# Layer 0 of two attention blocks: the low part of the turned tile and of x taken by GpSimd alone, with the token steps spread anew

**Profile.** One profiled execution on the slowest core, in us unless ns is written; L12 is line 12 of the kernel. 1 busy time (PEld: TensorE's weight loads), 2 busy tenths in 40 slices (PEclk: granted clock), 3 DMA queues, 4 the chain that ended last, 5 costly groups with the idle time before them and its releaser, 6 DMA issues.

```text
span 461.0 us, 7592 instructions; the slowest of 8 cores (452.0 to 461.0 us)
## 1 busy us (share of the span) xinstructions
PE 406.4 (88%) x2670; PEld 363.9 (79%) x2670; DVE 395.1 (86%) x624; ACT 293.5 (64%) x537; POOL 218.4 (47%) x145
## 2 busy tenths in 40 slices
PE   5777789899898988998899899899998998999994
PEld 4446679788787977887888889788888997888994
DVE  1499999999999999999999999999969437568872
ACT  2658668667867776787678777677847524344641
POOL 0264664676367638645764665486624401002321
PEclk8578899999999999999999999999999999799999
DMA  6828748845874686568458844774664300024443
GB/s 162 265 50 231 177 92 195 218 115 119 202 205 94 160 205 159 116 155 213 137 109 222 211 100 97 163 186 105 134 188 100 83 1 0 2 46 92 105 98 118
DMA packets 52533, 62.57 MB, mean 136 GB/s; under 512 B 5584, under 2 KB 45648, under 8 KB 52048
## 3 DMA queue, kind: packets, MB, share of 16 engines
q1 hardware_dynamic: 51952, 61.04, 53.7%
q10 hardware_dynamic: 544, 1.05, 0.9%
HBM read 19.60 MB, written 1.05 MB: 45 GB/s over the span
## 4 chain that ended last, share of the span: by engine, by line
DVE 53%; PE 31%; issue 7%; DMA 5%; ACT 2%; SPq 2%; POOL 0%; ACTq 0%; DVEq 0%
DVE turned L824 19%; PE a_ps L338 14%; DVE pexp L812 12%; PE m_ps L338 9%; PE s_ps L338 7%; DVE pt_lo L834 6%; DVE in_lo L799 5%; DVE z L842 3%; DMA x_raw<-x_dram 2%; DMA pt<-turned 2%; DVE kt L799 2%; DVE qs L799 2%; SPq L285 1%; DVE inv_sum L828 1%; DVE neg_max L1014 1%
## 5 line engine op out<-in xcount | busy, mean ns | idle before, releaser
L338 PE MATMUL a_ps<-v,pt_hi 128*128 128x256 f32 x1088 | 206.3, 290 | 34.8 <-DVE pt_lo L834 34.2
L338 PEld LDWEIGHTS a_ps<-v,pt_hi 128*128 128x128 f32 x1088 | 171.2, 193 | 52.6 <-DVE pt_lo L834 51.8
L1069 POOL TENSOR_TENSOR pt_lo<-pt,pt_hi 128x768 fp32r<-128x768 f32 (+2 forms) x72 | 132.7, 1843 | 169.1 <-ACT pt_hi L630 169.1
L338 PE MATMUL a_ps<-v,pt_lo 128*128 128x256 f32 x544 | 155.1, 285 | 0.0
L824 DVE STREAM_TRANSPOSE turned<-pexp 128x1024 f32<-128x1024 f32 x72 | 148.4, 2061 | 6.8 <-ACT pexp L754 3.7
L674 ACT ACTIVATE pexp<-pexp,neg_max 128x1024 f32<-128x1024 f32 x64 | 73.8, 1153 | 69.0 <-DVE neg_max L817 68.7
L338 PEld LDWEIGHTS a_ps<-v,pt_lo 128*128 128x128 f32 x544 | 105.3, 194 | 0.0
L630 ACT ACTIVATE pt_hi<-pt 128x256 fp32r<-128x256 f32 (+3 forms) x144 | 82.3, 619 | 27.1 <-DMA pt<-turned 26.6
L812 DVE CUSTOM_DVE_ANT_0 pexp<-s_ps,fixed 128x1024 f32<-128x1024 f32 x64 | 77.8, 1215 | 6.5 <-PE s_ps L338 6.5
L338 PE MATMUL s_ps<-kt,qs 128*128 128x512 f32 x256 | 71.8, 404 | 2.1 <-ACT kt L630 2.1
L1055 POOL TENSOR_TENSOR tok<-tok,shift 128x512 f32<-128x512 f32 x32 | 42.7, 1347 | 45.2 <-DMA tok<-x_tok_dram 25.9
(11 more groups left out here) (127 smaller groups left out, 416.1 us busy)
## 6 DMA issues: line engine op xcount, KB each, us to landing
pt<-turned SPq DMA_DIRECT2D x288, 128.0 KB, 2.7
tok<-x_tok_dram SPq DMA_DIRECT2D x15, 512.0 KB, 6.1
x_raw<-x_dram SPq DMA_DIRECT2D x14, 512.0 KB, 4.5
kt<-kt SPq DMA_DIRECT2D x7, 512.0 KB, 4.9
x_raw<-x_dram ACTq DMA_DIRECT2D x2, 512.0 KB, 9.8
tok<-qkv_w_dram SPq DMA_DIRECT2D x1, 768.0 KB, 7.2
out_dram<-u SPq DMA_DIRECT2D x3, 256.0 KB, 3.1
fixed<-consts_dram SPq DMA_DIRECT2D x1, 576.0 KB, 14.4
```

The costliest lines, as they stand in the source:

```text
L338: return nc.tensor.matmul(o, a, b, start=start, stop=stop)
L1069: nc.gpsimd.tensor_tensor(by_quadrants(pt_lo, n, part), by_chunks(n, part), by_quadrants(pt_hi, n, part).bitcast(F32), ALU.subtract)\
```

**Timings so far.**

| what | value |
|---|---|
| time, median of 3 runs | 465.5 us (461.27 to 469.31) |
| span of the profiled execution, slowest core | 461.0 us (cores 452.0 to 461.0 us) |
| TensorE (PE) busy | 406.4 us, 88% |
| VectorE (DVE) busy | 395.1 us, 86% |
| ScalarE (ACT) busy | 293.5 us, 64% |
| GpSimd (POOL) busy | 218.4 us, 47% |
| chain that ended last, by engine | DVE 53%, PE 31%, issue 7%, DMA 5% |

**Reference program.**

```python
# x: (8, 256, 32, 32) float32; N = 1024 tokens per image, 64 features for q and k
# layer 0
v = einsum('oc,bcn->bno', Wv, xf)
q = einsum('ic,bcn->bni', Wq, xf)
k = einsum('ic,bcn->bin', Wk, xf)
relation = softmax(einsum('bni,bim->bnm', q, k) / dist, axis=-1)
y = einsum('bnm,bmo->bno', relation, v)          # back to (b, c, h, w)
u = einsum('oc,bchw->bohw', Wu, y)
u_bn = batch_norm(u over b, h, w) * bn_gamma + bn_beta
x = relu(u_bn + x)
# layer 1: group norm, qkv projection, softmax attention, output projection, residual
h = group_norm(x) * w + b
q, k, v = split(qkv_w @ h + qkv_b)
out = x + proj_w @ (softmax(q^T k * C**-0.5) v) + proj_b
```

**Patch.** Who takes the low parts in layer 0, and in which step.

In layer 0 GpSimd takes `pt_lo` for all 8 chunks in one instruction (VectorE took 2 of them), and ScalarE writes `pt_hi` in one instruction where it had two. GpSimd also takes `in_lo` for images 1 to 7, four instructions of 128x512 for each image, which VectorE did. TensorE's `attend` now waits for the whole tile's low part ahead of its first matmul. The steps in which x's low parts are taken, tokens are loaded and shifted, and the semaphores they wait on, are set anew. Layer 1 keeps its division of `pt_lo`.

```diff
--- before.py
+++ after.py
@@ -56,9 +56,14 @@
     return 1 if b == 1 else NT * (b - 1)
 
 
-def pool_from(layer, n):
-
-    return 2 if layer == 0 else 3 if n < NT - 2 else 6
+def pool_from(n):
+
+    return 3 if n < NT - 2 else 6
+
+
+def lo_parts(layer, n):
+
+    return (slice(0, NT),) if layer == 0 else (slice(0, pool_from(n)), slice(pool_from(n), NT))
 
 
 def at_step(table, g):
@@ -71,15 +76,15 @@
 K_DOUBLED = {b: qk_step(b) + 3 for b in range(1, B)}
 
 X_SPLIT = {(b, h): NT * (b - 2) + 3 + h for b in range(2, B) for h in range(2)}
-X_LO_TAKEN = {(b, h, k): h if b == 1 else NT * (b - 2) + 4 + KC * h + k
+X_LO_TAKEN = {(b, h, k): h if b == 1 else NT * (b - 2) + 3 + 3 * h + k
               for b in range(1, B) for h in range(2) for k in range(KC)}
 X_LOAD = {(b, h): (1, 3)[h] if b == 2 else NT * (b - 2) + h for b in range(2, B) for h in range(2)}
-V_SHIFT = {(b, p): NT * (b - 1) + ((4, 5, 6, 7) if b == 1 else (3, 4, 5, 5))[p]
+V_SHIFT = {(b, p): NT * (b - 1) + (4 if b == 1 else 2) + p
            for b in range(1, B) for p in range(NT // 2)}
 V_SPLIT = {(0, 2): 0, (0, 3): 0}
-V_SPLIT |= {(b, p): NT * (b - 1) + 5 + p for b in range(1, B) for p in range(NT // 2)}
+V_SPLIT |= {(b, p): NT * (b - 1) + (6 if b == 1 else 5) + p for b in range(1, B) for p in range(NT // 2)}
 V_LO_TAKEN = {(b, p): step + 1 for (b, p), step in V_SPLIT.items() if b > 0}
-TOK_LOAD = {(b, h): (2, 4)[h] if b == 1 else NT * (b - 1) + 2 + h
+TOK_LOAD = {(b, h): (2, 4)[h] if b == 1 else NT * (b - 1) + 2 * h
             for b in range(1, B) for h in range(2)}
 W0_FOLD = 3
 
@@ -198,16 +203,17 @@
         x_loaded, tok_loaded = sems("x_loaded"), sems("tok_loaded")
         tok0_loaded = sem("tok0_loaded")
         wqk_hi_done, wqk_lo_done = sem("wqk_hi_done"), sem("wqk_lo_done")
-        x_hi_done, x_lo_done = sem("x_hi_done"), sem("x_lo_done")
+        x_hi_done, x_lo_dve, x_lo_pool = sem("x_hi_done"), sem("x_lo_dve"), sem("x_lo_pool")
         k_hi_done, k_lo_done, k0_twice, k_twice, q_hi_done, q_lo_done = (
             sem(s) for s in ("k_hi_done", "k_lo_done", "k0_twice", "k_twice", "q_hi_done",
                              "q_lo_done"))
         mean_set, shift_ps, shift_ready, tok_shifted, v_hi_done, v_lo_done = (
             sem(s) for s in ("mean_set", "shift_ps", "shift_ready", "tok_shifted", "v_hi_done",
                              "v_lo_done"))
-        scores, shifts, exps, blocks_turned, pt_hi_done, pt_lo_dve, pt_lo_pool, inv_sums, values = (
+        scores, shifts, exps, blocks_turned, pt_hi_done, pt_lo_pool, inv_sums, values = (
             sems(s) for s in ("scores", "shifts", "exps", "blocks_turned", "pt_hi_done",
-                              "pt_lo_dve", "pt_lo_pool", "inv_sums", "values"))
+                              "pt_lo_pool", "inv_sums", "values"))
+        pt_lo_dve = sem("pt_lo_dve")
         pt_moved = [[sem(f"pt_moved{block}_{slot}") for slot in range(2)] for block in range(2)]
         scaled = sem("scaled")
         qk_proj, z_hi_done, z_lo_done, ones_set = (
@@ -279,7 +285,8 @@
                 sp.wait_ge(blocks_turned[layer], n + 1)
                 if n >= 2:
 
-                    sp.wait_ge(pt_lo_dve[layer], n - 1)
+                    if layer == 1:
+                        sp.wait_ge(pt_lo_dve, n - 1)
                     sp.wait_ge(pt_lo_pool[layer], n - 1)
                 for i in range(QUADS):
                     sp.dma_start(pt[:, n % 2, i, :, :].rearrange("p a c -> p (a c)"),
@@ -288,7 +295,10 @@
 
             def load_x(b, h):
 
-                sp.wait_ge(x_lo_done, KC * (2 * b + h - 1))
+                if b == 1:
+                    sp.wait_ge(x_lo_dve, KC * (h + 1))
+                else:
+                    sp.wait_ge(x_lo_pool, KC * (2 * (b - 2) + h + 1))
                 sp.dma_start(x_raw[:, :, half(h)], x_v[b, :, :, half(h)]).then_inc(x_loaded[h], 16)
 
             def load_tokens(b, h):
@@ -310,8 +320,7 @@
                 for b, h in at_step(X_LOAD, g):
                     load_x(b, h)
                 for b, h in at_step(TOK_LOAD, g):
-                    if h == 0:
-                        sp.wait_ge(v_lo_done, NT // 2 * b)
+                    sp.wait_ge(v_lo_done, NT // 2 * (b - 1) + NT // 4 * (h + 1))
                     load_tokens(b, h)
 
                 if g == LOAD_W1:
@@ -349,7 +358,10 @@
                 if b >= 1:
                     pe.wait_ge(q_lo_done, 2 * b + h - 1)
                 for k in range(KC):
-                    pe.wait_ge(x_lo_done, KC * (2 * b + h) + k + 1)
+                    if b == 0:
+                        pe.wait_ge(x_lo_dve, KC * h + k + 1)
+                    else:
+                        pe.wait_ge(x_lo_pool, KC * (2 * (b - 1) + h) + k + 1)
                     last = mm3(m_ps[:, h, :], wqk_hi[:, k, :], wqk_lo[:, k, :],
                                in_hi[:, k, half(h)], in_lo[:, k, half(h)], k == 0, k == KC - 1)
                 last.then_inc(qk_proj, 1)
@@ -374,7 +386,10 @@
             def attend(layer, n):
                 t = n % NT
                 slot = n // NT % 2 if layer == 0 else OWN % 2
-                pe.wait_ge(pt_lo_dve[layer], n + 1)
+                if layer == 0:
+                    pe.wait_ge(pt_lo_pool[0], n + 1)
+                else:
+                    pe.wait_ge(pt_lo_dve, n + 1)
                 if layer == 0 and n >= 2:
                     pe.wait_ge(z_lo_done, n - 1)
                 elif layer == 0 and n == 0:
@@ -386,8 +401,8 @@
                 elif layer == 1:
                     pe.wait_ge(added, n - 3)
                 for m in range(NT):
-                    if m == pool_from(layer, n):
-                        pe.wait_ge(pt_lo_pool[layer], n + 1)
+                    if layer == 1 and m == pool_from(n):
+                        pe.wait_ge(pt_lo_pool[1], n + 1)
                     if t == 0 and m % 2 == 0:
                         if layer == 0:
                             pe.wait_ge(v_lo_done, NT // 2 * (n // NT) + m // 2 + 1)
@@ -650,7 +665,7 @@
                 if n >= 2:
                     act.wait_ge(values[layer], n - 1)
                 act.wait_ge(pt_moved[layer][n % 2], moves_before(n) + 16 * QUADS)
-                for part in (slice(0, pool_from(layer, n)), slice(pool_from(layer, n), NT)):
+                for part in lo_parts(layer, n):
                     copy(by_quadrants(pt_hi, n, part), by_chunks(n, part))\
                         .then_inc(pt_hi_done[layer], 1)
 
@@ -828,12 +843,12 @@
                 nc.vector.reciprocal(inv_sum[:, t:t + 1], row_sum[:, t:t + 1])\
                     .then_inc(inv_sums[layer], 1)
 
-            def take_lo(layer, n):
-                dve.wait_ge(pt_hi_done[layer], 2 * n + 1)
-                part = slice(0, pool_from(layer, n))
+            def take_lo(n):
+                dve.wait_ge(pt_hi_done[1], 2 * n + 1)
+                part = lo_parts(1, n)[0]
                 nc.vector.tensor_tensor(by_quadrants(pt_lo, n, part), by_chunks(n, part),
                                         by_quadrants(pt_hi, n, part).bitcast(F32), ALU.subtract)\
-                    .then_inc(pt_lo_dve[layer], 1)
+                    .then_inc(pt_lo_dve, 1)
 
             def take_z_lo(n):
                 t = n % NT
@@ -852,10 +867,10 @@
                 less_hi(qs[INTER:P, b % 2, half(h)], m_ps[0:INTER, h, :],
                         qs[0:INTER, b % 2, half(h)]).then_inc(q_lo_done, 1)
 
-            def split_x_lo(b, h, k):
-                dve.wait_ge(x_hi_done, KC * h + k + 1 if b == 0 else 2 * KC + 2 * (b - 1) + h + 1)
+            def split_x0_lo(h, k):
+                dve.wait_ge(x_hi_done, KC * h + k + 1)
                 less_hi(in_lo[:, k, half(h)], x_raw[:, k, half(h)], in_hi[:, k, half(h)])\
-                    .then_inc(x_lo_done, 1)
+                    .then_inc(x_lo_dve, 1)
 
             def add_gram(b):
                 dve.wait_ge(gram_done, NT * (b + 1))
@@ -890,7 +905,7 @@
             less_hi(wqk_lo[:, :, :], wqk_raw[:, :, :], wqk_hi[:, :, :]).then_inc(wqk_lo_done, 1)
             for h in range(2):
                 for k in range(KC):
-                    split_x_lo(0, h, k)
+                    split_x0_lo(h, k)
             for h in range(2):
                 take_qk_lo(0, h)
             dve.wait_ge(shift_ps, 1)
@@ -900,16 +915,12 @@
                     scale_scores(g)
                 if 1 <= g <= TILES:
                     turn_blocks(0, g - 1)
-                if H_LAG <= g < TILES + H_LAG:
-                    take_lo(0, g - H_LAG)
                 if g == W0_FOLD + 1:
                     split_fold(0)
                 for b in at_step(GRAM_ADDED, g):
                     add_gram(b)
                 for b, h in at_step(QK_LO_TAKEN, g):
                     take_qk_lo(b, h)
-                for b, h, k in at_step(X_LO_TAKEN, g):
-                    split_x_lo(b, h, k)
                 for i in at_step(Z_TAKEN_DVE, g):
                     dve.wait_ge(z_turns, i + 1)
                     nc.vector.tensor_copy(
@@ -1033,7 +1044,7 @@
```

(17 more changed lines are left out.)

**Forecast.** VectorE was taken to bind layer 0, with TensorE waiting for its low part. From 465.5 us, 29 us of wait saved and 11 us given back by GpSimd made 447.5 us, between 438 and 459 us.

**After the run.** New time over old: 0.962, so faster.

The kernel after takes 450.94 us (median of 4 runs, 446.74 to 455.56), the kernel before 466.5 us beside it. The ratio is 0.962, with a 95% interval of 0.955 to 0.969: faster by 3.8%, some 17.7 us of 466.5 (the two medians are 15.6 us apart).

What follows compares the result with a forecast made beforehand.

Steps and rivals of the forecast that it cites:

- That VectorE binds: Layer 0, middle stretches: VectorE is busy 43.1 of 44 us, TensorE 39.1 to 39.3, GpSimd 27.0 to 27.5.
- The wait itself: TensorE's idle time in layer 0, 20.6 us in 220 us: waiting for VectorE's low-part instruction behind the transpose.
- The new floor: Layer 0 after the change: TensorE's 4.65 us of work a step binds, with GpSimd hardly shorter at 4.5 us.
- The gain at best: Layer 0: TensorE's wait of about 0.5 us a step goes, over 58 steps 29 us, giving 437 us.
- The give-back by GpSimd's queue: GpSimd in layer 0: steps with full pt_lo plus two instructions lose 1.5 to 2 us an image, some 12 us.
- VectorE's relief: VectorE in layer 0: pt_lo's 0.68 us and in_lo's 0.48 us leave each step; 3.9 us are left.
- The weakest term: Layer 0: moving in_lo takes 0.48 us a step off VectorE and adds 0.67 us to GpSimd.
- The rival: Layer 0: GpSimd's late pt_lo delays quadrant moves and rounding; 5.3 us a step, about 470 us; slower by over 2%: 0.05.

**Why the prediction was right in its total, and what it had wrong inside.**

The main cause of the gain is that VectorE's busy time in a step of layer 0 (the work for one tile of 128 query rows) fell from 5.11 us, the longest of all engines, to 4.24 us, below TensorE's 4.63; the step fell from 5.22 to 4.83 us. In variants of both kernels the step followed that busy time (us per step over 40 steps of one core at a granted clock of 1.00; the last column is the median span of all cores with a mean granted clock of 0.945 or more, over all executions; no core has a mean of 1.00, as the clock is lower at the start, 0.80 and 0.86 in the first 60 us of the two cores of the first and the seventh row):

| variant | VectorE busy | step | TensorE busy | GpSimd busy | span |
|---|---|---|---|---|---|
| before | 5.11 | 5.22 | 4.74 | 3.15 | 456.1 |
| changed, a transpose of 0.96 us that nobody waits for added on VectorE | 4.99 | 5.06 | 4.73 | 4.12 | 452.7 |
| before, in_lo mostly left out | 4.91 | 5.08 | 4.71 | 3.16 | 446.5 |
| only in_lo moved | 4.90 | 5.07 | 4.67 | 3.63 | 455.4 |
| changed, a transpose of 0.69 us added in the same way | 4.76 | 4.94 | 4.68 | 4.12 | 446.4 |
| only pt_lo moved | 4.69 | 4.88 | 4.70 | 3.74 | 438.1 |
| changed | 4.24 | 4.83 | 4.63 | 4.12 | 442.2 |
| changed, GpSimd's added work left out | 4.21 | 4.63 | 4.57 | 3.13 | 427.8 |

The first six rows are VectorE's busy time plus 0.07 to 0.19 us. (Rows two and three stand beside a before of 456.3 us, and the third starts layer 0 some 4 us earlier than before.) In the first four VectorE is clearly the longest; in the next two TensorE is within 0.1 us of it, and in the last two VectorE has slack. The strongest single number: with a transpose of 0.96 us that nobody waits for put on VectorE in each step, the changed kernel took 462.92 us against 464.95 before (ratio 0.991), where the change alone has 0.962. That kernel keeps pt_lo on GpSimd and the one-piece rounding of pt_hi on ScalarE, so neither of these by itself is what gave most of the gain.

Part of VectorE's time before was waiting, not work. Of the 40 subtractions for pt_lo on one core, the 18 that met no GpSimd instruction took 0.39 to 0.42 us, and the mean of all was 0.67 us; the others ended about 0.3 us behind the end of a GpSimd instruction. So the move also ended a wait that GpSimd's own work had caused.

The total. On cores at full clock in the profiled executions, GpSimd's first pt_lo in layer 0 to its last took 324.3 us before and 305.5 us after (medians), 18.8 us less; the first began 2.2 us later (36.2 and 38.4 us). That leaves 16.6 us, and the median spans of these cores are 456.5 and 440.0 us. The gain a step is not the same everywhere: it was 5.21 - 4.84 = 0.37 us in the 40 middle steps and nothing in the last seven (4.4 us both before and after).

Point by point:

- That VectorE binds, TensorE waiting for the low part that stands behind the transpose, was right: busy 5.11 of 5.22 us. The wait itself was mostly the symptom. Moving only in_lo left that place as it was and still shortened the step from 5.21 to 5.07 us; and taking pt_lo off VectorE while filling VectorE again lost most of the gain. The place has a smaller share, less than 0.1 us a step by an estimate: at a like busy time of VectorE the step was that much longer with pt_lo on it (5.07 at 4.90, against 5.06 at 4.99).
- The new floor was right: TensorE's work of 4.65 us was forecast, and with GpSimd's added work left out the step was 4.63 us. The gain at best was then 5.21 - 4.63 = 0.58 us a step, not the 0.5 us of the forecast.
- The give-back by GpSimd's queue was right in kind and size. Forecast were 11 to 12 us, by 1.5 to 2 us an image, from steps where in_lo joins a full pt_lo; the step is 4.83 us with the queue full and 4.63 without, 0.2 x 58 = 12 us. In the three images within tiles 17 to 40, which hold in_lo, an image took 8 x (4.93 - 4.71) = 1.8 us longer with GpSimd's added work than without it (starts of pt_lo, medians of cores at full clock). TensorE's wait for GpSimd's `pt_lo` over those 40 steps of core 3 is 7.8 us with it and 2.4 without.
- VectorE's relief was sized too high: 3.9 us left were forecast, 4.24 measured. One part is a count: in_lo was taken as four instructions in every 8 steps, 0.48 us, but only 16 fall in the 40 steps, 16 x 0.957 / 40 = 0.38 us, and the rows before had 18 in 50 tiles, 0.34 us. The other part, 5.11 - 0.67 - 0.38 = 4.06 us against 4.24, is that durations of neighbouring instructions can overlap in the records, so that one can free less than its row says: the added transpose of 0.69 us raised busy time from 4.24 to only 4.76. The Trainium skill, "Perfetto Trace Analysis", section "Optimizing Scalar/DVE Operations", says that the profiled latency of a VectorE instruction is longer than its engine time, as the write acknowledgement overlaps with the next instruction; this agrees with the 0.17 us that the added transpose did not cost.
- The weakest term is that of in_lo, 0.48 of the 1.16 us taken off VectorE. It was worth nothing in the total. By the forecast's own figures pt_lo alone brings VectorE to 5.1 - 0.68 = 4.4 us, under TensorE's 4.65, so that in_lo had nothing left to give, and its move costs GpSimd 0.67 us a step; the sum didn't say so. With pt_lo alone moved the kernel took 446.57 us (ratio 0.954, 0.944 to 0.964), no slower than with both; its step was 4.88 us and the whole change's 4.83. With in_lo alone moved it took the time of before (0.995). Two things ate the gain there: GpSimd's added instructions held VectorE's pt_lo up (671 to 822 ns in the mean), and layer 0 started 3 us later.
- That later start was not forecast at all. GpSimd has image 1's in_lo behind image 0's eight token instructions; with in_lo left on VectorE its first `pt_lo` began at 35.2 us, not 39.6 (medians of all cores; before, 36.2). With the whole change but in_lo cut to one column in 512 it began at 36.4 us, so most of the delay is the length of GpSimd's in_lo instructions, not only their place. How the delay runs on to the first `pt_lo` was not followed. The opening of GpSimd's queue on core 3 of the changed kernel, and TensorE's wait there (15 to 60 us):

```profile
17.21 4.99 POOL L1066 TENSOR_TENSOR tok<-tok,shift 128x512 f32<-128x512 f32 x4 [16.76 <-DVE shift L912]
22.17 4.95 POOL L1073 TENSOR_TENSOR v<-tok,v 128x512 fp32r<-128x512 f32 x4
27.08 4.95 POOL L1087 TENSOR_TENSOR in_lo<-x_raw,in_hi 128x512 fp32r<-128x512 f32 x4
...
PE m_ps L347 <- POOL in_lo L1087: 7.3, 1, 7.3
```

- In the same stretch of the kernel before, TensorE's wait for in_lo was one for VectorE, 3.5 us in all on core 0. Over the eight cores it was 3.0 to 5.3 us before and 7.2 to 8.3 us after:

```profile
PE m_ps L338 <- DVE in_lo L799: 3.5, 3, 1.8
```

So the forecast of 447.5 us against 450.94 came from a right limit, a right floor and a right give-back. The overrated relief did no harm, since VectorE ended below TensorE either way. Part of the closeness is luck: the gain at best was forecast 0.08 us a step too small, and the later start of 2 to 3 us was left out, two errors of a few us that went against each other.

The rival, GpSimd's queue as a bottleneck worse than VectorE had been, did not come about: GpSimd was busy 4.12 us a step, not 4.5. Its full `pt_lo` took 2.41 us where 2.51 were forecast, and the 16 `in_lo` of 1.31 us come to 0.52 us a step in that stretch, not 0.67.

What stays open: whether the new token steps help in themselves. Moving in_lo without them wasn't tried, and the intervals of "only pt_lo" and "whole change" overlap. By the cores of high clock pt_lo alone was even 4 us shorter (438.1 and 442.2 us), about what the later start costs, but the two were timed in different sessions. What the rounding of pt_hi in one instruction on ScalarE is worth wasn't tried either.

**What to carry to other kernels.**

In this kernel the step was the busiest engine's busy time plus a small remainder. Where that holds, move work off that engine only until another is longest; here the second move bought nothing. When the receiver holds up the giver's two-input instructions, as GpSimd did VectorE's here, count what the receiver's new instructions do to those that stay with the giver: with pt_lo moved, the in_lo left on VectorE grew from 0.96 to 1.37 us, and with in_lo moved, pt_lo from 0.67 to 0.82 us. Count a rare instruction by how many fall in the stretch, not by how many an image has. Look at the fill of the pipeline too, where a queue that is slack later can be the one that everybody waits for.

**What the runs showed of the hardware that was not expected.**

- The mean of an instruction on VectorE can hide two cases. With 128x1 in place of 128x512 of `in_lo` it was 495 ns in the mean of 16. Of these, 11 met no GpSimd instruction and took 0.15 to 0.18 us; 5 met one and took 1.25 to 1.28 us. Two of them on core 4, and the GpSimd instruction that the second met, which ended at 164.71 us:

```profile
133.37 0.15 DVE L799 TENSOR_TENSOR in_lo<-x_raw,in_hi 128x1 fp32r<-128x1 f32 x1
...
163.46 1.28 DVE L799 TENSOR_TENSOR in_lo<-x_raw,in_hi 128x1 fp32r<-128x1 f32 x1
```

```profile
163.12 1.59 POOL L1056 TENSOR_TENSOR tok<-tok,shift 128x512 f32<-128x512 f32 x1
```

  On GpSimd the 128x1 form took 191 ns.
- A contiguous 128x512 transpose on VectorE took 693 ns and a 128x768 one 963, where the kernel's own 128x1024, with a permuted pattern, takes 2.07 us. Drawn on from the two contiguous lengths, 128x1024 would take 1.23 us (an estimate), so the pattern is the likely reason; a contiguous one of that length was not run.
- Cores of one chip in one execution can have different granted clocks. Core 1 and core 2 of the kernel after, 90 to 134 us (windows, one row each):

```profile
90.00:134.00 44.00, 43.55 (x283) 41.22 (x283) 36.66 (x57) 31.41 (x51) 36.06 (x23) 0.81 0.66 166
```

```profile
90.00:134.00 44.00, 42.59 (x305) 39.55 (x305) 38.10 (x61) 34.60 (x57) 38.91 (x24) 1.00 0.65 168
```

At 0.81 TensorE is busy 99% of the time and gets through 283 matmuls where the other does 305. The less VectorE binds, the more a lower clock costs: between cores with a mean granted clock of 0.88 to 0.93 and those of 0.945 or more, the median spans differed by 5.9 us before, by 9.5 us with the change and by 12.5 us with GpSimd's added work left out.
